# The per-tile spread of keys and queries in a test-time-training scan, moved from POOL to ACT

## The edit

The four spread instructions of a tile go from POOL's program to ACT's. They become `activation` with the function Copy and a per-partition scale. Those of tile 0 run on ACT ahead of `key_rows(0, 0, h)`. Those of tile T + 1 run in tile T behind the rate: one at n = 1, two at n = 2, one at n = 3, the last in front of `zbar_out`. The wait for `w_updated` goes with them. On POOL, `rates(T + 1)` now waits for `grad_ready` of T * CH, which is the last gradient of tile T - 1, in place of what the wait for `w_updated` ensured.

```diff
-                def spread(T, p):
-                    pool.wait_ge(kq_loaded[p], kq_in(T))
-                    for j in range(4):
-                        nc.gpsimd.tensor_scalar(kqE[:, p, :, :, j // 2, j % 2, :], kqc[:, j // 2, :, p * CH:(p + 1) * CH, :],
-                                                k.chan_head[:, j % 2:j % 2 + 1], None, ALU.mult).then_inc(kqE_ready, 1)
...
-                spread(0, 0)
                 rates(0, 0)
                 masked(0, 0, 0)
...
                     masked(T, p, 1)
                     if T < TILES - 1:
                         if T > 0:
-                            pool.wait_ge(w_updated, T * CH + 2)
-                        spread(T + 1, 1 - p)
+                            pool.wait_ge(grad_ready, T * CH)
                         rates(T + 1, 1 - p)
                         masked(T + 1, 1 - p, 0)
...
+                def spread(T, p, j):
+
+                    act.wait_ge(kq_loaded[p], kq_in(T))
+                    nc.scalar.activation(kqE[:, p, :, :, j // 2, j % 2, :], kqc[:, j // 2, :, p * CH:(p + 1) * CH, :], ACT.Copy,
+                                         scale=k.chan_head[:, j % 2:j % 2 + 1]).then_inc(kqE_ready, 1)
...
+                for j in range(4):
+                    spread(0, 0, j)
                 for h in range(2):
                     key_rows(0, 0, h)
...
                         if n == 0:
                             raw_out(T, 1)
+                        if n in (1, 2, 3) and T < TILES - 1:
+                            if n == 1:
+                                act.wait_ge(w_updated, T * CH + 2)
+                            for j in ((0,), (1, 2), (3,))[n - 1]:
+                                spread(T + 1, 1 - p, j)
                         if n == 3 and T > 0:
                             zbar_out(T - 1, 1 - p, 1)
```

## What the kernel has to compute

```python
def step(carry, inp):
    W1c, b1c = carry
    xq, xk, xv, et = inp
    Z1 = xk @ W1c + b1c
    grad = _ln_l2_bwd(Z1, xv - xk, g, bb)
    Attn1 = jnp.tril(xq @ xk.swapaxes(-1, -2))
    b1_bar = b1c - jnp.tril(et) @ grad
    Z1_bar = xq @ W1c - et * Attn1 @ grad + b1_bar
    last_eta = et[..., -1, :, None]
    W1n = W1c - (last_eta * xk).swapaxes(-1, -2) @ grad
    b1n = b1c - (last_eta * grad).sum(-2, keepdims=True)
    return ((W1n, b1n), xq + _ln(Z1_bar, g, bb, EPS_IN))
```

## Where the time went without the edit

| | |
|---|---|
| median of 3 runs | 3131.47 us (3129.29 to 3134.38) |
| the profiled execution's own time | 3130.91 us |
| its span, first to last instruction | 3129.1 us |
| granted TensorE clock over the span | 0.713 |
| busy: PE, DVE, ACT, POOL | 68%, 86%, 43%, 35% |

### Profiler output for the unedited kernel

One profiled execution on the slowest core, in us unless ns is written; L12 is line 12 of the kernel. 1 busy time (PEld: TensorE's weight loads), 2 busy tenths in 40 slices (PEclk: granted clock), 3 DMA queues, 4 the chain that ended last, 5 costly groups with the idle time before them and its releaser, 6 DMA issues. The chain is left out here.

```text
span 3129.1 us, 126704 instructions
## 1 busy us (share of the span) xinstructions
PE 2123.1 (68%) x49112; PEld 1492.2 (48%) x49112; DVE 2701.0 (86%) x10562; ACT 1351.4 (43%) x4849; POOL 1104.3 (35%) x1329
## 2 busy tenths in 40 slices
PE   1000000377777759999999999999999999566689
PEld 1000000244444446666666666666666666333379
DVE  6999999799999968888888888888888888699966
ACT  5100200155555535555555555555555555343455
POOL 0000000078888843333333333333333333244300
PEclk9999999999999955555555555555555555577789
DMA  4000000133333322222222222222222222322112
GB/s 170 0 0 0 0 0 0 56 126 133 137 136 131 137 74 48 48 47 47 47 48 45 47 47 48 48 47 47 48 46 48 45 47 48 91 96 97 68 72 100
DMA packets 379974, 197.12 MB, mean 63 GB/s; under 512 B 260016, under 2 KB 349368, under 8 KB 378296
## 3 DMA queue, kind: packets, MB, share of 16 engines
q1 hardware_dynamic: 378216, 189.41, 21.7%
q10 hardware_dynamic: 1232, 0.39, 0.1%
HBM read 98.14 MB, written 91.52 MB: 61 GB/s over the span
## 5 line engine op out<-in xcount | busy, mean ns | idle before, releaser
L1046 POOL TENSOR_TENSOR scan_lhs<-scan_raw_sb,scan_pair_mask 128x128 f32<-128x128 f32 x392 | 172.9, 462 | 939.7 <-ACT scan_raw_sb L1085 939.7
L1108 ACT ACTIVATE scan_sc_root<-scan_st 128x1 f32<-128x1 f32 x784 | 158.9, 203 | 691.2 <-DVE scan_st L1308 691.2
L1038 POOL TENSOR_SCALAR scan_kq_blocks<-scan_kq_compact,constants 128x256 f32<-128x256 f32 x392 | 359.2, 932 | 9.8 <-DMA scan_kq_compact<-dram_kq_features 9.4
L1161 PE MATMUL scan_zbar_ps<-scan_grad_sum,constants 32*32 32x128 f32 x1568 | 358.4, 406 | 0.0
L1188 PE MATMUL scan_w_ps<-scan_grad,scan_lhs_scaled 32*64 32x32 f32 x6264 | 341.8, 299 | 0.0
L764 PE MATMUL ps_qk<-constants,proj_w_nat 128*128 128x128 f32 x8 | 2.2, 434 | 499.5 <-DMA proj_b_row<-in_ttt_b_dram 499.5
L1182 PE MATMUL scan_z_ps<-scan_grad,scan_lhs_scaled 32*32 32x32 f32 x6264 | 258.1, 246 | 121.3 <-DVE scan_grad L1325 108.4
L460 DVE SCALAR_TENSOR_TENSOR pool<-pool,limits 128x12768 f32<-128x12768 f32 (+2 forms) x24 | 322.1, 13421 | 2.4 <-POOL pool L398 1.6
L1118 ACT ACTIVATE scan_lhs_scaled<-scan_lhs,scan_sc_rq 128x128 f32<-128x128 f32 x784 | 315.1, 402 | 8.2 <-DVE scan_sc_rq L1313 1.3
L1306 DVE CUSTOM_DVE_ANT_0 scan_sc_y<-scan_z_ps,scan_g_lr 128x32 f32<-128x32 f32 x784 | 150.0, 191 | 150.3 <-PE scan_z_ps L1182 133.2
L1177 PEld LDWEIGHTS scan_zbar_ps<-scan_w_state,scan_kq_blocks 64*32 64x32 f32 x6272 | 154.8, 136 | 237.7 <-issue 224.9
(11 more groups left out here) (294 smaller groups left out, 5792.6 us busy)
## 6 DMA issues: line engine op xcount, KB each, us to landing
dram_scan_rows<-proj_row SPq DMA_DIRECT2D x98, 272.0 KB, 2.1
scan_rows<-dram_scan_rows SPq DMA_DIRECT2D x784, 34.0 KB, 2.1
dram_kq_features<-proj_kqT SPq DMA_DIRECT2D x98, 256.0 KB, 2.1
scan_kq_compact<-dram_kq_features SPq DMA_DIRECT2D x196, 128.0 KB, 2.5
image<-in_x_dram SPq DMA_DIRECT2D x8, 1568.0 KB, 19.9
dram_q_tokens<-proj_qk_rotated SPq DMA_DIRECT2D x98, 128.0 KB, 1.7
dram_scan_outputs<-scan_zbar SPq DMA_DIRECT2D x784, 16.0 KB, 1.6
fin_z<-dram_scan_outputs SPq DMA_DIRECT2D x14, 896.0 KB, 5.0
```

The source lines that it names most:

```text
L1038: nc.gpsimd.tensor_scalar(kqE[:, p, :, :, j // 2, j % 2, :], kqc[:, j // 2, :, p * CH:(p + 1) * CH, :], k.chan_head[:, j % 2:j % 2 + 1], N ...
L1161: last = nc.tensor.matmul(zb_ps[half][rows_of(r), 0:HALF * HD], k.pair_ones[rows_of(r)], gsum[rows_of(r), at:at + HALF, :].rearrange("p n ...
```

## On the chip

New time over old: 0.9962, so close to no change.

The kernel after the change takes 3118.65 us (median of 6 runs, 3116.58 to 3123.05) against 3130.38 for the kernel before beside it: a ratio of 0.9962 (95% interval 0.9952 to 0.9972), 11.7 us less. The forecast was 3115, 16 us less. The profiled execution is the slowest of the six, 3123.05 us with a span of 3121.2.

A forecast was written before the change was run, and what follows sets the result against it. DVE's chain plus one short trip to PE bounds each chunk; -15 (spread) - 4 (rates) + 0 (ACT) + 3 (keys) = -16 us from 3130.9 gives 3115, range 3099 to 3130 (the forecast's own 3107 to 3123).

The forecast's parts named there:

- Part 1: Chunks 1 and 2 of odd tiles: the spread leaving POOL no longer stretches DVE's instructions, -15 us over 97 tiles.
- rival 5: Wherever it runs on POOL, each spread instruction holds DVE its whole 0.92 us; 175 us freed, 2956; chance 0.01.
- Part 2: POOL's rates start when their rows land, mostly chunk 3, holding DVE less; 6 us less estimated, -4 taken.
- the forecast's signs: Signs of being right: the mean times of DVE's instruction groups fall, the gradient's most.
- Rivals 1 and 3: Rates on DVE: 1, mostly early in hold, 0.33 us a tile, 3128, chance 0.14; 3, quiet places, 0.08, 3104, 0.12.
- Part 3: ACT, chunks 1 to 3: spreads of 0.49 us fit into idle time before the next root, cost 0.
- Rival 2: ACT: a spread over about 0.65 us makes chunk 3's root late; at 0.824, +33 us, 3148; chance 0.12.
- Part 4: End of tile: the n = 3 spread delays output copy, SP's stores, keys load and PE's chunk 7 products; +3 us.
- the forecast's own signs of being wrong: DVE waiting for chunk 3's root, rates stretching m or gradient in most tiles, or chunk 0 growing with PE's keys wait.
- Rival 4: PE's keys come a quarter microsecond late in two tiles of three, +16 in place of +3, 3128; chance 0.03.
- Part 5: Ahead of chunk 0 and at the changed waits: first spread moving to ACT and waits met early cost 0.

The follow-up runs named there:

- the pair of kernels that differ in it alone: Key loads ahead of output stores and rates held until chunk 4's zc, spread on ACT against on POOL: 3093.92 us (0.9874) and 3108.32 us (0.9924).
- idle spread: Kernel after, with POOL also running four old-shape tensor_scalar between idle buffers at the old place: 3139.60 us, ratio 1.0020 to the kernel before.
- four in one chunk: Kernel after, with all four ACT spreads of a tile in chunk 2: 3137.12 us, ratio 1.0016 to the kernel before.
- with that chunk undisturbed: Kernel after, with POOL's rates held until the zc of chunk 4: 3109.48 us, ratio 0.9926 to the kernel before.

## Review

### Why the forecast came out as it did, step by step

- **Part 1, the spread leaves POOL, -15 us.** Chunks 1 and 2 gave 13.8, and the pair of kernels that differ in it alone says 14.4. The idle spread brings the cost back. The reading that a spread instruction holds DVE for about the first quarter microsecond alone holds up: the 91 two-input instructions in the kernel before that began behind the start of one and were lengthened were held until 0.26 us behind that start (median; the same beside the idle spread), of its 0.93. One group doesn't fit: 43 yc began 0.02 us behind a start and lost only 0.02; why is open. By the whole-instruction rule (rival 5) the gain would have been 175 us. The forecast also says that the rates fit this rule, and misreads its own row there: of the 0.68 us of m, 0.25 are its own, so the hold was 0.43 of the rates' 0.63, and with a hold to their end m would have taken some 0.89.
- **Part 2, the rates, -4 us.** Chunk 3 gave 6.7, near the 6 that the estimate said before I rounded it down: 14.7 us in 96 tiles is 0.153 a tile against 0.175 worked out. Before, the rates had lengthened m in 30 of the 96 chunks 3, by 0.41 us on average; after, in 14, by 0.19, and 25 chunks 3 were not lengthened at all, against 6. So m's mean fell most, and not the gradient's, as the forecast's signs had it. That the estimate came so near is in part luck: it assumes starts spread evenly over a chunk, but 19 of 96 fall into the first 0.2 us of one and 3 between 0.4 and 0.6, and the cost before was 21.4, not 23. Rivals 1 and 3 (0.33 and 0.08) are out.
- **Part 3, ACT, 0.** The spread takes 0.497 us on ACT (0.49 taken), two leave 0.31 before the root (0.32 worked out), and the root's wait is unchanged at 1.7 us. Rival 2 is out; its mechanism is real, as four in one chunk show.
- **Part 4, the keys behind the output copy, +3 us.** This is the term that was mis-sized: it was 10 in chunk 0. The mechanism, its place and its delay were as described: the copy ends 1.72 us after the y of its chunk against 1.41 before (medians of tiles 4 to 91). Chunk 0 growing with PE's wait for keys, which came, was one of the forecast's own signs of being wrong. The forecast had one tile in eight wait a quarter microsecond; 27 weight loads waited, 0.6 us on average and up to 1.1. Two things were left out. SP's eight stores vary by up to 2.9 us, which fits waits that are long where they come; no run holds the stores still. And a shorter chunk 3, the forecast's own gain, comes with later keys: with that chunk undisturbed the loss in chunk 0 grows to 20.4. Rival 4 was this mechanism at 16 us; the measured 10 lies between it and +3.
- **Part 5, the edges, 0.** The first y comes 1.0 us later and the stages behind the scan take 1.9 us longer in the profiled execution, though nothing there changed; SP's first load of the scan was already 1.2 us late. I put that down to the spread of runs; this execution is the slowest of six.

The sum of the scan is -13.8 - 6.7 + 10.0 - 0.1 = -10.6 us for the tiles counted, where -16 was forecast. Part 4 was 7 us too small, and parts 1 and 2 together gave 1.5 more than forecast (1.2 less and 2.7 more), so the forecast came near in part because its errors offset each other.

### What to carry to other kernels

Where one engine's chain is the bound, work beside it is worth only the stretches that it causes there, so count the stretched instructions and sort them by what ran over their start. Moving work behind an engine's next instruction also moves whatever that instruction releases: follow the queue from there to its last reader (here ACT's copy, SP's stores, SP's loads, PE), and look at how late the latest loads already are, not at the median. A saving can eat the slack of a transfer that it never touches, so remove such a wait first: here the order of SP's queue was worth as much as the change.

### What the runs showed that I had not expected

- Holding an instruction can be a gain: the rates start some 2.1 us later in the tile than in the kernel after (8.4 us into it against 6.3, medians), the two masks 0.9 and 2.3 us later, and the scan is faster for it, as each then starts just behind m.
- In that place the rates ran from 2023.75 to 2024.40 and the gradient, also with two SBUF inputs, from 2024.24, unstretched, although the rates weren't over. That needs no explanation by DVE having come first. Where the rates came first, in the kernels before and after, the 137 instructions that they lengthened by more than 0.04 us were held until 0.42 to 0.50 us behind the rates' start, and of the 17 that began more than 0.45 behind it, while the rates still ran, none was lengthened by more than 0.04. The gradient here began 0.49 behind it.
- A POOL `tensor_scalar` of 128x256 takes 0.93 us, a `tensor_tensor` of the same size 0.63 and a memset 0.31, and of the two that hold DVE the longer held it for the shorter share of its time (0.26 us, against 0.42 to 0.50 of the 0.63).
